# A counting sort of graph edges: column counts from digit one-hots ahead of it, node degrees counted beside it, first table scaled at its end

**Profiler page.** How to read it: one execution, slowest core, us unless ns; L and a number is a source line. 1 busy time by engine, 2 the same in 40 slices (tenths; PEclk the granted TensorE clock), 3 DMA queues, 4 the chain that set the end, 5 groups by cost and what they waited for, 6 DMA issues and landing times. The chain is left out here.

```text
span 7842.6 us, 121554 instructions
## 1 busy us (share of the span) xinstructions
PE 5150.8 (66%) x24437; PEld 4210.3 (54%) x24438; DVE 3766.1 (48%) x6989; ACT 2088.5 (27%) x5799; POOL 4815.0 (61%) x5002
## 2 busy tenths in 40 slices
PE   5645555477776777769555557966776766677676
PEld 1211111266666676666333336956766665666666
DVE  9988888522222222238576665372222229223322
ACT  6600000011222111225455553161121114222222
POOL 5567777577776777764677772007734760773476
PEclk8766666555555555559776766585576559556755
DMA  0011111111121111114111111131143115112322
GB/s 20 0 35 39 39 43 39 35 27 27 44 53 46 27 27 27 27 34 163 50 38 38 38 38 44 37 132 27 27 126 101 27 39 181 27 27 81 91 54 52
DMA packets 350854, 397.51 MB, mean 51 GB/s; under 512 B 160304, under 2 KB 168240, under 8 KB 350448
## 3 DMA queue, kind: packets, MB, share of 16 engines
q1 hardware_dynamic: 186064, 238.95, 9.5%
q0 software_dynamic: 150528, 131.36, 9.0%
q10 hardware_dynamic: 14112, 25.70, 0.9%
HBM read 211.57 MB, written 182.44 MB: 50 GB/s over the span
## 5 line engine op out<-in xcount | busy, mean ns | idle before, releaser
L766 PE MATMUL PS<-work 128*128 x14112 | 3110.7, 422 | 1214.6 <-DVEq L750 1214.6
L766 PEld LDWEIGHTS PS<-work 128*128 128x128 f32 x14112 | 3039.5, 332 | 1290.1 <-issue 1290.1
L741 DVE TENSOR_TENSOR work<-iota,PS 128x1024 f32<-128x1024 f16 x882 | 1076.8, 1221 | 3238.2 <-issue 1457.5
L718 POOL DMA_INDIRECT work<-t_g,work x1568 | 1479.4, 944 | 553.6 <-issue 477.3
L718 POOL DMA_INDIRECT work<-t_y,work x784 | 739.8, 944 | 932.1 <-DMA work<-idx_d 693.8
L718 POOL DMA_INDIRECT work<-t_s,work x784 | 739.7, 943 | 646.3 <-DMA work<-idx_s 408.0
L933 PE MATMUL PS<-vmix,work 128*128 128x192 bf16 (+1 forms) x2352 | 500.2, 375 | 354.5 <-ACT work L956 350.4
L546 PE MATMUL PS<-work,upper 128*128 128x392 f16 x782 | 352.6, 451 | 488.6 <-DVE work L411 481.0
L1376 PE MATMUL PS<-w_sb,work 128*128 128x128 f32 x3528 | 468.3, 286 | 147.2 <-ACT work L1435 109.0
L546 PEld LDWEIGHTS PS<-work,upper 128*128 128x128 f16 x782 | 79.3, 101 | 870.4 <-DVE work L411 870.4
L1376 PEld LDWEIGHTS PS<-w_sb,work 128*128 128x128 f32 x3528 | 421.2, 195 | 232.7 <-ACT work L1435 91.3
(11 more groups left out here) (189 smaller groups left out, 5005.9 us busy)
## 6 DMA issues: line engine op xcount, KB each, us to landing
work<-r SPq DMA_DIRECT2D x196, 256.0 KB, 2.7
r<-work SPq DMA_DIRECT2D x147, 256.0 KB, 2.3
work<-t_g,work POOLq DMA_INDIRECT x1568
t_y<-work SPq DMA_DIRECT2D x98, 256.0 KB, 2.0
t_s<-work SPq DMA_DIRECT2D x98, 256.0 KB, 2.1
work<-in_x SPq DMA_DIRECT2D x49, 256.0 KB
t_g<-work SPq DMA_DIRECT2D x49, 256.0 KB
t_g<-work ACTq DMA_DIRECT2D x49, 256.0 KB
```

Source lines behind the costliest of these rows:

```text
L718: e.indirect_dma_start(out=rows[:, (k * BT + u) * D:(k * BT + u + 1) * D], out_offset=None, in_=q.table, in_offset=bass.IndirectOffsetOnAx ...
L741: nc.vector.tensor_tensor(onehot[w].rearrange("p (u k) -> p u k", u=GS), iota16[:, 0:P].unsqueeze(1).to_broadcast([P, GS, P]), key_bank(q) ...
L766: ins = nc.tensor.matmul(PS[:, ds(at[GS + u], D)], onehot[w][:, u * P:(u + 1) * P], rows[:, ds(at[u], D)], start=False, stop=True, skip_gr ...
```

**Starting point.**

| | before |
|---|---|
| median of 3 runs | 7854.37 us |
| profiled execution, its own time | 7844.39 us |
| its span in the profile | 7842.6 us |
| granted TensorE clock over the span | 0.622 |
| PE, VectorE, ScalarE, GpSimd busy | 66%, 48%, 27%, 61% |

**Reference program.**

```python
h = jnp.maximum(_layernorm(x, axis=-1), 0.0)
x = x + _L0_gnn_ref(h, edge_index, 3)
...
# _L0_gnn_ref
ei = jnp.concatenate([adj_t, adj_t[::-1, :]], axis=1)
row, col = (ei[0], ei[1])
deg = jax.ops.segment_sum(jnp.ones_like(col, dtype=x.dtype), col, num_segments=n)
deg_inv_sqrt = jnp.where(deg > 0, jax.lax.rsqrt(deg), 0.0)
w = deg_inv_sqrt[row] * deg_inv_sqrt[col]
out_ls = []
cur = x
for _ in range(num_layers):
    out_ls.append(cur)
    msg = w[:, None] * cur[row]
    cur = jax.ops.segment_sum(msg, col, num_segments=n)
return jnp.mean(jnp.stack(out_ls), axis=0)
```

**Patch.** The column counts are made by themselves: a column is split into two digits (25 by 16), their one-hots come from VectorE for 28 tiles at a time, and 392 small products add them up; the counts go through DRAM to be laid out anew. The sort starts from them. Within its sweep ScalarE makes the column one-hots of the second side and the partition one-hots of both sides, by a square and a Relu of 1 minus it, and two more products per tile add up the degrees. One group is now 8 tiles with one chunk of the layer norm spread between them; the normed chunks stay in SBUF unscaled. At the end the degrees are read out, 14 wide pieces are scaled by the inverse roots and stored as the first table. The tables of steps are made after the second group; the payloads are laid out by ScalarE; the picked products are written to PSUM; the first pass starts its sums from a small tile of zeros, and the setting of the whole of acc to zero is gone. The diff, cut to its core:

```diff
 CE = CC * D
 PAIRS = CC // 2
-G4 = 4
-GROUPS = ETILES // G4
+GT = ETILES // CHUNKS
+OHS = 4
...
+            e.wait_ge(dve_prep, 1)
+            for s in range(2):
+                e.dma_start(col_counts[s:s + 1, :].rearrange("o (a b) -> (o a) b", b=CL),
+                            hist_sb[CH * s:CH * (s + 1), CL * s:CL * (s + 1)]).then_inc(counts_out, 16)
+            e.wait_ge(counts_out, 32)
+            for s in range(2):
+                e.dma_start(col_n[:, BCOLS * s:BCOLS * (s + 1)],
+                            col_counts[s:s + 1, 0:COLS].rearrange("o (i j) -> (o i) j", j=BCOLS)).then_inc(counts_in, 16)
...
+            def chunk(n, h):
+                e.wait_ge(v1_done, n + 1)
+                e.sem_inc(issuing, 1)
+                e.dma_start(chunk_of(per_partition(r_0), n), R0[h]).then_inc(first_stored[h], 16)
+                if not (isinstance(n, int) and n + 2 >= CHUNKS):
+                    e.dma_start(X0[h], chunk_of(per_partition(x_in), n + 2)).then_inc(x_in_loaded[h], 16)
...
+            for k in range(WIDES):
+                e.wait_ge(wide_made, k + 1)
+                e.dma_start(per_partition(t_g0)[:, k * WE:(k + 1) * WE], acc[:, k * WE:(k + 1) * WE]).then_inc(wide_stored, 16)
...
-            def degree_tile(t, h):
-                for s in range(2):
-                    wait_past(e, deg_mm, 2 * (t - 2) + s + 1)
-                    v.tensor_scalar(oh_m[h][s], iota16[:, 0:COLS], r_m[:, ds(t + s * ETILES, 1)], None,
-                                    ALU.is_equal).then_inc(deg_oh, 1)
...
+            step(v.tensor_copy(ti, r_m))
...
+            step(v.tensor_scalar(ti, ti, 4, None, ALU.logical_shift_right))
...
+                h = k % 2
+                wait_past(e, hist_mm, HIST * (k - 1))
+                for ohs, n, digit in ((hist_hi[h], CH, digits[0]), (hist_lo[h], CL, digits[1])):
+                    v.tensor_tensor(ohs.rearrange("p (t s n) -> p t s n", s=2, n=n),
+                                    iota16[:, 0:n].unsqueeze(1).unsqueeze(1).to_broadcast([P, HIST, 2, n]),
+                                    digit[:, :, k * HIST:(k + 1) * HIST].rearrange("p s t -> p t s").unsqueeze(3).to_broadcast(
+                                        [P, HIST, 2, n]), ALU.is_equal).then_inc(hist_oh, 1)
...
+            e.wait_ge(hist_mm, ETILES)
+            v.tensor_copy(hist_sb[0:2 * CH, :], PS[0:2 * CH, 3584:3584 + 2 * CL]).then_inc(dve_prep, 1)
...
+            e.wait_ge(counts_in, 32)
...
+            def column_onehot(t, u):
+                v.tensor_scalar(oh_c[0][u % OHS], iota16[:, 0:COLS], r_m[:, ds(t, 1)], None, ALU.is_equal).then_inc(rk_oh, 1)
+            def group(m, c, before):
...
+                last = isinstance(g, int) and g + 1 == CHUNKS
+                for u in range(GT):
+                    t = g * GT + u
+                    if not (last and u == GT - 1):
+                        column_onehot(t + 1, u + 1)
+                    for s in range(2):
+                        e.wait_ge(rk_low, 2 * t + s + 1)
+                        v.tensor_tensor_reduce(PS[:, 2048 + 512 * s:2048 + 512 * s + COLS], PS[:, 512 * s:512 * s + COLS],
+                                               oh_c[s][u % OHS], 1.0, 0.0, ALU.mult, ALU.add,
+                                               posf[:, s * GT + u:s * GT + u + 1]).then_inc(rk_pick, 1)
+                    if u in (1, 4, 6):
+                        first_vector(e, g, c, m, u, link)
+                e.wait_ge(rk_pick, 2 * GT * (g + 1))
+                link(v.tensor_copy(pos_i, posf))
+                v.tensor_scalar(pos_lo, pos_i, P - 1, None, ALU.bitwise_and)
+                link(v.tensor_scalar(pos_hi, pos_i, 7, None, ALU.logical_shift_right))
...
+            step(v.tensor_tensor(deg_sum, deg[:, 0:COLS], deg[:, COLS:], ALU.add))
+            v.tensor_scalar(maxdeg[:, :], deg_sum, 1.0, None, ALU.max).then_inc(dve_prep, 1)
...
+            step(v.reciprocal(dinv[:, :], rdeg[:, :]))
+            step(v.tensor_scalar(deg_sum, deg_sum, 1.0, None, ALU.is_ge))
+            step(v.tensor_tensor(dinv[:, :], dinv[:, :], deg_sum, ALU.mult))
+            for k in range(WIDES):
+                wide = acc[:, k * WE:(k + 1) * WE].rearrange("p (c d) -> p c d", d=D)
+                v.tensor_tensor(wide, wide, dinv[:, k * WIDE:(k + 1) * WIDE].unsqueeze(2).to_broadcast([P, WIDE, D]),
+                                ALU.mult).then_inc(wide_made, 1)
...
+            mean, var, rstd, root = stat[0]
+            x, here = X0[h], chunk_of(acc, n)
+            if u == 1:
+                e.wait_ge(x_in_loaded[h], 16 * (j + 1))
+                link(v.tensor_reduce(mean, c3(x), AX.X, ALU.add))
+                v.scalar_tensor_tensor(c3(CEN0), c3(x), float(D), bc(mean), ALU.mult, ALU.subtract).then_inc(centered, 1)
+            elif u == 4:
+                e.wait_ge(squared, n + 1)
+                v.tensor_reduce(var, c3(SQ0), AX.X, ALU.add).then_inc(var_ready, 1)
+            else:
+                e.wait_ge(root_ready, n + 1)
+                link(v.reciprocal(rstd, root))
+                link(v.scalar_tensor_tensor(c3(here), c3(CEN0), 0.0, bc(rstd), ALU.max, ALU.mult))
+                wait_past(e, first_stored[h], 16 * j)
+                v.scalar_tensor_tensor(R0[h], here, 1.0 / 3.0, x, ALU.mult, ALU.add).then_inc(v1_done, 1)
...
+            def column_square(t, u):
+                wait_past(e, rk_oh_d, t - 1)
+                e.activation(sq_c[u % 2], iota16[:, 0:COLS], ACT.Square, scale=-1.0,
+                             bias=r_m[:, ds(t + ETILES, 1)]).then_inc(rk_sq_d, 1)
+            def column_onehot(t, u):
+                e.wait_ge(rk_sq_d, t + 1)
+                wait_past(e, rk_low, 2 * (t - OHS + 1) + 2 if not (isinstance(t, int) and t < OHS) else 0)
+                e.activation(oh_c[1][u % OHS], sq_c[u % 2], ACT.Relu, scale=-1.0, bias=ones32).then_inc(rk_oh_d, 1)
+            def row_square(t, u):
+                wait_past(e, deg_row, t - 1)
+                for s in range(2):
+                    ins = e.activation(sq_p[u % 2][:, s * P:(s + 1) * P], iota16[:, 0:P], ACT.Square, scale=-1.0,
+                                       bias=q_p[:, ds(t + s * ETILES, 1)])
+                ins.then_inc(deg_sq, 1)
+            def row_onehot(t, u):
+                e.wait_ge(deg_sq, t + 1)
+                wait_past(e, deg_mm, t - 1)
+                e.activation(oh_p[u % 2], sq_p[u % 2], ACT.Relu, scale=-1.0, bias=ones32).then_inc(deg_row, 1)
...
+                    if not isinstance(t, int) or t + 1 < ETILES:
+                        row_square(t + 1, u + 1)
+                    row_onehot(t, u)
+                    if u == 2:
+                        e.wait_ge(centered, g + 1)
+                        e.activation(SQ0, CEN0, ACT.Square).then_inc(squared, 1)
+                    if u == 5:
+                        e.wait_ge(var_ready, g + 1)
+                        e.activation(stat[0][3], stat[0][1], ACT.Sqrt, scale=1.0 / D, bias=eps_sb).then_inc(root_ready, 1)
+                wait_past(e, sent[c], 16 * 2 * GT * m)
+                for s in range(2):
+                    n = GT * pay_n[s]
+                    e.copy(pring[s][c], pays[s][:, ds(g * n, n)]).then_inc(rk_pay, 1)
...
-                k, w = t0 * (DU // 2) + u // 2, u // 2 % 2
-                e.wait_ge(deg_row, k + 1)
-                t = t0 * DU + u
...
+            def tile(t, u):
+                for s, made in enumerate((rk_oh, rk_oh_d)):
+                    if not (isinstance(t, int) and t == 0):
+                        e.wait_ge(rk_pick, 2 * (t - 1) + s + 1)
+                        mm(PS[:, 512 * s:512 * s + COLS], upper16[:, :], oh_c[s][(u - 1) % OHS], start=False, stop=False,
+                           skip_group_check=True)
+                    e.wait_ge(made, t + 1)
+                    mm(PS[:, 512 * s:512 * s + COLS], lower16, oh_c[s][u % OHS], start=False, stop=True,
+                       skip_group_check=True).then_inc(rk_low, 1)
+                e.wait_ge(deg_row, t + 1)
+                for s in range(2):
+                    ins = mm(PS[:, 1024 + 512 * s:1024 + 512 * s + COLS], oh_p[u % 2][:, s * P:(s + 1) * P], oh_c[s][u % OHS],
+                             start=isinstance(t, int) and t == 0, stop=True, skip_group_check=True)
+                ins.then_inc(deg_mm, 1)
...
-            for u in range(DU // 2):
-                distances(u, u % 2)
-            with e.Fori(1, ETILES // DU) as j:
-                for u in range(DU // 2):
-                    distances(DU // 2 * j + u, u % 2)
-            def two_groups(m):
+            def group(m, c):
+                e.wait_ge(rk_row, 2 * m + c + 1)
+                e.wait_ge(rk_pay, 2 * (2 * m + c + 1))
+                e.sem_inc(issuing, 1)
...
-        def prep_sync_end(e):
-            for c in range(2):
-                e.wait_ge(sent[c], 16 * G4 * GROUPS)
...
-                e.copy(bank(b), acc[:, ds(n * BANK, BANK)]).then_inc(seeded, 1)
```

(211 more changed lines are left out.)

319 lines of the change are left out of this document (81 added, 238 removed).

**Predicted.** The prediction took GpSimd's scattering DMAs to bound the sort, with about 57 us behind it unchanged; only the earlier first scatter counted: 7854 - 312 = 7542 us, predicted as 7545 us, range 7485 to 7680.

**After the run.** Run time went up by 1.7%.

The changed kernel takes 7990.47 us (median of 4 runs, 7985.57 to 7992.65) against 7852.91 us before in the same runs: a ratio of 1.0174, 95% interval 1.0157 to 1.0192. It is slower by 137.6 us where 309 us less was forecast. The profiled execution took 7988.52 us, its span is 7986.7 us, and the granted TensorE clock over it is 0.586 instead of 0.622.

The account below looks back on a forecast made before the run.

Parts of the forecast that it names:

- the sort stays at GpSimd's pace: In the sort, GpSimd's 784 scattering DMAs, 1.31 us each, were to keep setting the pace.
- GpSimd's 21 us: In the sort, GpSimd's scattering DMAs take 21.0 us per group of 8 tiles.
- 16 to 18: In the sort, ScalarE's new instructions and other work were to take 16 to 18 us per group.
- 75%: In the sort, TensorE's busy share was to rise from 50% to about 75%.
- a chain of TensorE, VectorE and ScalarE: In the sort, 28 us per group against GpSimd's 21, ending at 7885 us; slower had chance 0.03.
- the three terms given for it: Before the first scatter: digit one-hots 44 us, small steps and DRAM trip 35 us, reading edges 25 us.
- the 312 us to be gained there: Before the sort: first scatter near 115 us instead of 427, minus 312 us.
- Behind the last scatter: After the sort: scaling and store, partly overlapped with last DMAs and list loading, about 57 us as before.
- The mis-sized term: At the phase's end: scaling in 14 pieces of 2.4 us, 34 us, and the store of 12.8 MB.

**Why the prediction was wrong.**

**The cause of the measured outcome.** The sort went from 1030.6 us to 1503.5 us because the change closed a ring of waits between TensorE and ScalarE, at TensorE's lower clock. In each tile TensorE's degree products wait for ScalarE's one-hot of partitions; on ScalarE this one-hot stands behind the column one-hot made three tiles ahead; that one waits, since four buffers are used in turn, for the last rank product of this very tile; and the next tile's rank products stand behind the degree products on TensorE. The two engines work by turns, 2.18 us and 1.66 us, 3.84 us per tile and 30.7 us per group of 8. With ScalarE's order turned round and not one instruction changed, the kernel took 7508.96 us instead of 7990.47. With the order kept and the lead cut from three tiles to two it took 7511.61 us. With two squares of 0.58 us moved out of the ring it took 7766.06 us, 224 us less, which is 392 times 0.57. With the two degree products of each tile cut from 392 to 8 columns, which leaves the degrees uncounted, it took 7785.32 us, 205 us less: work in the ring counts on either engine.

**The step that failed.** The prediction said that the sort stays at GpSimd's pace, since no engine's work per group comes to GpSimd's 21 us. It added up the busy time of each engine and compared the sums. The sums were good: in the turned order, where the sort is at GpSimd's pace, ScalarE was busy 836 of 970 us, about 18 us per group, where 16 to 18 were forecast, and TensorE 576 of 970 us, or 59%, where 75% was forecast at a lower clock than the 0.84 that it had. But a sum of busy time tells what an engine can do when its inputs are ready. It says nothing of the order in which two engines, each working through its own list, wait for one another. All that was needed stood in the kernel: the wait of the column one-hot for the rank products of tile t, and the partition one-hot written below it.

**The rival that was named.** The prediction held that a chain of TensorE, VectorE and ScalarE might take 28 us per group and would then end at 7885 us, and gave the slower side a chance of 0.03. The form was close and the chance far too small. The chain measured 30.7 us and ran through TensorE and ScalarE alone; VectorE's picks hung on it from the side. The chain had not been followed through the waits, so its 28 us were assumed and not worked out, and that they came near 30.7 is luck.

**The front.** The first scatter was forecast near 115 us, though the three terms given for it, 44, 35 and 25 us, come to 104. It came at 108.3, so the 312 us to be gained there were 319; in the turned order it came at 98.5. The 28-tile digit one-hots took 35.5 us where 44 were forecast.

**Behind the last scatter.** 57 us were forecast and 41.6 measured, 32.0 in the turned order. The mis-sized term is the scaling with its store: the 14 multiplications took 27.2 us where 34 were forecast, and far more of them than forecast ran beside the last DMAs. In the turned order they began 43.8 us before the end of the last scatter and ended 16.6 us before it. The DMA engines moved 347 GB/s meanwhile and 336 or more until 1128 us, when the store was through, 7 us before the last scatter ended. So neither stood behind it, and the 21.0 us of setting acc to zero that had stood there before were gone. In the changed kernel the scaling began only 22.2 us before the end of the last scatter, and its store was still landing while the lists were loaded: the DMA engines moved 356 GB/s during the scaling and no less than that, for both, until about 1632 us, some 20 us behind the last scatter.

**What the forecast was worth otherwise.** With the ring open the kernel took 7508.96 us where 7545 was predicted for it. The parts by the traces are 329 us less ahead of the first scatter, 6 us more in the sort and 25 us less behind it, together 348 us, the difference of the spans (7842.6 and 7494.2). The design of the change was sound; the place of one line was not.

What stays open: whether more than four buffers for the column one-hots would open the ring as well was not tried. Nor is it known how the closed ring would fare at the full clock, for it never ran there. Four products of rank and two of degree would then take about 1.0 us instead of 2.0, by the 0.33 us between their starts at the lower clock and the 0.17 us at the higher. By this estimate a turn would still be some 2.9 us, above the 2.6 us per tile of GpSimd's DMAs, but only about 100 us of the 473 lost in the sort would be left: the rest is the price of ring and low clock together. The low clock by itself would cost the sort nothing, by the same estimate, as six products in 2.0 us are below GpSimd's 2.6.

**What to carry to other kernels.**

Before adding up busy times, follow each wait of one tile through the order of instructions on each engine until it comes back to its start, and price the loop: the time per tile is the larger of the busiest engine's and the longest such loop divided by the number of tiles that it spans (here 3.84 us over one tile; over two, below the 2.6 us of GpSimd). A wait for a free buffer is a link of such a loop like any other, so work whose result is wanted at once goes ahead of work that is made for later tiles. When in a profile all engines of a stretch are half busy and two of them name each other as what ended their waits, look for this loop; turning two lines round may be the whole cure.

**What the runs showed of the hardware.**

**The clock followed neither the number of products nor TensorE's idle time.** In the closed ring TensorE made 315 products in 200 us, with a wait of 1.7 us in every tile, and the granted clock was 0.50, its lower level of 1.2 GHz, from the first scatter to the last tiles of the sort. With the ring shortened by the two squares it made 371 in 200 us, with a wait of 1.1 us in every tile, 34% of the time, and the clock was 0.50 still. Before the change, with 306 and waits of up to 12 us, it was 0.70. With the lead cut to two tiles TensorE waited 367 of 880 us, 42%, and was granted 0.82; with ScalarE's order turned round it made 463 products in 200 us and was granted 0.85. The rise itself can be seen in the last tiles of the changed kernel: TensorE, which had paused after every 2.1 us of products, worked without a wait from 1575.14 us on, and at about 1579.6 us the products fell from 0.53 to 0.33 us. The Trainium skill, page "TensorE: Matmul & The Clock Gate", section "What's actually happening", says that the throttled state is the default and activity releases it; these last tiles agree, and so does the stretch without any product from 1091 to 1119 us in the turned order, where the clock was 0.50. That the regular pauses of the closed ring are what kept its clock down fits these rows, but no run shows it by itself.

**VectorE's wide multiplications slowed GpSimd's DMAs.** The timeline of the turned order, around the scaling of the first table (14 multiplications with both inputs in SBUF):

```profile
1087.79 0.97 POOL L705 DMA_INDIRECT tab_d<-work  x1 [0.30 <-issue]
...
1091.27 27.18 DVE L486 TENSOR_TENSOR acc<-acc,dinv 128x1792 f32<-128x1792 f32 x14
1091.77 2.37 POOL L705 DMA_INDIRECT tab_s<-work  x1 [0.30 <-issue]
1093.32 25.48 SPq L299 DMA_DIRECT2D t_g<-acc  x14
...
1096.37 1.63 POOL L705 DMA_INDIRECT tab_s<-work  x1 [0.30 <-issue]
...
1117.66 1.63 POOL L705 DMA_INDIRECT tab_d<-work  x1 [0.30 <-issue]
...
1119.60 0.97 POOL L705 DMA_INDIRECT tab_s<-work  x1 [0.30 <-issue]
```

The first scattering DMA that began while they ran took 2.37 us and the next 13 took 1.63 us each, instead of 0.97: about 10 us in all. It was the multiplications and not the stores. The one of 2.37 us began 1.55 us before the first store was issued, and the DMAs right after the last multiplication took 0.97 us again while the DMA engines still moved 382 GB/s (1119 to 1123 us). In the sort of the same kernel, from 300 to 1080 us, the 39 scattering DMAs that overlapped a short VectorE instruction with two inputs in SBUF (L548, 0.69 us) took 1.12 us on average, the others 0.97. The Trainium skill, page "SBUF — State Buffer", section "Who interferes with whom", says that a VectorE instruction with two inputs in SBUF contends with a GpSimd instruction that reads SBUF; this trace agrees, if the scattering DMA is such an instruction, which no run tests by itself. The same section reports a probe in which `tensor_tensor` did not stall the DMA; in this trace the DMA instructions were lengthened by 0.66 us.
